# Half of the transfers into the mixing layout, those of the odd groups, issued from GpSimd's queue

## The chip, the cores and the metric

The kernel runs on one core of a Trainium2 chip. The metric is the device time of the whole program in microseconds. The kernel before was run three times: median 5122.05 us, lowest 5119.62, highest 5127.10. Times inside the program come from one profiled execution.

## The reference, cut to what matters

The reference takes x of shape (8, 512, 128), eight sequences of 512 tokens, through eight residual sublayers. The change touches the seventh alone: attention with 16 heads of 64, whose causal scores get a distance bias and a correction that a small network computes across the heads, for each pair of positions by itself:

```python
scores = jnp.einsum('bhid,bhjd->bhij', q, k) * scale
...
attn_t = jnp.transpose(scores, (0, 2, 3, 1))
kerple_t = jnp.broadcast_to(jnp.transpose(kerple, (1, 2, 0))[None], attn_t.shape)
combined = jnp.concatenate([attn_t, kerple_t], axis=-1)
hdn = jax.nn.gelu(jnp.dot(combined, w1) + b1, approximate=False)
refined = jnp.dot(hdn, w2) + b2
...
scores = scores + kerple[None] + refined
...
weights = jax.nn.softmax(scores, axis=-1)
out = jnp.einsum('bhij,bhjd->bhid', weights, v)
```

The network has 16 + 16 inputs (the heads' scores and their biases) and 32 hidden values, and 16 outputs.

## The kernel before, in words

Each engine has a stream of instructions of its own, written out by hand; they meet at semaphores. A loop over the eight sequences runs on every engine, and one pass through it takes about 640 us. SyncE (SP) has no arithmetic: its stream is transfers and waits.

In the seventh sublayer (`mixed_attention`) the 512 query rows are taken in four blocks, `ib` 0 to 3, of 128 rows. For one block:

- TensorE computes the raw scores of 16 heads, ScalarE copies them out of PSUM (line 644, counted by `e_evac`). They lie as 128 query rows on the partitions, with the heads behind one another.
- To mix across heads, the heads must lie on partitions. So 16 transfers bring them into the mixing layout: the transfer of group `g` (0 to 15) reads 8 partitions (8 query rows), 16 heads and `width(ib, g)` columns, and writes 128 partitions (8 rows x 16 heads) of that width. Width is `128 * ib + 32 * (g // 4 + 1)`: 32 to 128 columns in block 0, 416 to 512 in block 3, in float32. Line 363 issues all 16 from SP's queue. The groups fall into four quarters, and each quarter has one semaphore, `e_dma[g // 4]`. From group 4 on the target overlaps what the previous block still uses, so SP waits ahead of group 4: for `e_vp` (projection of the values) in block 0, for `e_pv` (the previous block's product of weights and values, line 1445) in the others.
- `mix(n)` on TensorE multiplies a group with the first matrix (line 1401, two halves) once its quarter has landed. VectorE adds the table part of the hidden values (line 1008), ScalarE takes the gelu (line 656), TensorE multiplies with the second matrix (line 1417). Meanwhile GpSimd adds the bias table to the group in place, once the first mixing has read it (line 486, counted by `e_fk`), and VectorE joins the two and takes the row maximum (line 1022, counted by `e_fin`).
- TensorE's order is mix(0), mix(1), and then for each group the first mixing of group g + 2, followed by the second of group g. The second mixing of group n waits for `e_gelu` of n and for `e_fin` of group n - 2, since the two share a PSUM bank.
- GpSimd also sets the columns beyond the width to zero with four memsets per quarter (line 482), ahead of groups 0, 4 and 8.
- Softmax, transposes and the product with the values follow when all 16 groups are done.

Earlier in each sequence another sublayer spreads its queries and keys with transfers of one shape (line 323, 64 pieces of 1 KB), of which some are issued from SP's queue and ten from GpSimd's; TensorE waits for them ahead of line 1219, and line 1264 is a wait whose value depends on the sequence. Semaphores in the list `cleared` are set back at the end of each sequence by SP; others, such as `b_spread_pool`, count on through all sequences.

Of the kernel before, what the change touches and what calls it, by code (L numbers as in the profile page):

```python
# [28 lines left out]
TT = T // P  # L29
# [24 lines left out]
QROWS = P // E_HEADS  # L54
STEP = 32
TABLE = T + STEP
GROUPS = P // QROWS
# [27 lines left out]
def build(nc, x, w_a, w_f, w_b, w_c, w_d, w_e, w_proj, rows, out, last=8):  # L85
# [3 lines left out]
    with ctx:  # L89
# [4 lines left out]
        def sem(name):  # L94
            return ctx.enter_context(nc.semaphore(name))
# [114 lines left out]
        sequence_go = sem("sequence_go")  # L210
        x_loaded = sem("x_loaded")
        b_spread_pool = sem("b_spread_pool")
        out_stored = sem("out_stored")
        setup_act = sem("setup_act")
        setup_dve = sem("setup_dve")
# [45 lines left out]
        e_vp, e_vs, e_sc, e_evac = seq_sem("e_vp"), seq_sem("e_vs"), seq_sem("e_sc"), seq_sem("e_evac")  # L261
        e_dma = [seq_sem(f"e_dma{q}") for q in range(4)]
        e_zero = seq_sem("e_zero")
        e_m1, e_hadd, e_gelu, e_m2 = seq_sem("e_m1"), seq_sem("e_hadd"), seq_sem("e_gelu"), seq_sem("e_m2")
        e_fk, e_fin, e_nmx, e_exp = seq_sem("e_fk"), seq_sem("e_fin"), seq_sem("e_nmx"), seq_sem("e_exp")
        e_ptc_act = seq_sem("e_ptc_act")
        e_tp, e_ptc, e_pv, e_div = seq_sem("e_tp"), seq_sem("e_ptc"), seq_sem("e_pv"), seq_sem("e_div")
# [13 lines left out]
        def width(ib, g):  # L281

            return P * ib + STEP * (g // 4 + 1)
# [13 lines left out]
        def raw_scores(ib):  # L297

            return REGIONS[ib % 2].rearrange("p (h j) -> p h j", h=E_HEADS)
# [5 lines left out]
        def mixed(ib, g, lo, hi):  # L305

            at = T * (4 * (3 - g // 4) + g % 4)
            return REGIONS[(ib + 1) % 2][:, at + lo:at + hi]
# [19 lines left out]
        @block.sync  # L329
        def _(sp):  # L330
            def load_x(b):
                sp.dma_start(x_in, x[bass.ds(b, 1)].rearrange("o (t p) d -> p (o t) d", p=P)).then_inc(x_loaded, 16)

            def sequence(b, load_next):

                sp.dma_start(proj, w_proj[:, :]).then_inc(e_w, 16)
                if last >= 3:

                    sp.wait_ge(b_ones, 1)  # L340
                    for which, part, prod in SPREAD:
                        sp.wait_ge(b_split, 3 * which + part + 1)
                        spread(sp, 0, which, part, prod).then_inc(b_spread_even, 16)
                    for which, part, prod in SPREAD[POOL_SPREADS:]:
                        spread(sp, 1, which, part, prod).then_inc(b_spread_odd, 16)

                    for ib in range(TT):
                        sp.wait_ge(b_mTs, ib + 1)
                        for a in range(2):
                            at = 64 * a + B_ROWS  # L350
                            sp.dma_start(b_qs[at:at + 3, :, P * ib:P * (ib + 1)],
                                         b_maxT[24 * a:24 * a + 24, ib % 2, :]).then_inc(b_mrows[ib % 2], 16)
                if last >= 7:
                    for ib in range(TT):

                        sp.wait_ge(e_evac, 16 * (ib + 1))
                        for g in range(GROUPS):
                            if g == 4 and ib == 0:
                                sp.wait_ge(e_vp, 8)
                            if g == 4 and ib:  # L360
                                sp.wait_ge(e_pv, 2 * ib)
                            n = width(ib, g)
                            sp.dma_start(mixed(ib, g, 0, n),  # L363
                                         raw_scores(ib)[QROWS * g:QROWS * (g + 1), :, 0:n]).then_inc(e_dma[g // 4], 16)
                if last >= 7:

                    sp.wait_ge(front_done, 4)
                    for s in cleared_early:
                        sp.sem_clear(s)
                    sp.wait_ge(e_pv, 2 * TT)  # L370
                    sp.wait_ge(e_w, 16)
                else:
                    sp.wait_ge(x_done, 1)
                if load_next:
                    load_x(b + 1)
                sp.wait_ge(x_done, 1)
                sp.dma_start(out[bass.ds(b, 1)].rearrange("o (t p) d -> p (o t) d", p=P), X[:, :, :]).then_inc(out_stored, 16)
                if last < 7:
                    sp.wait_ge(e_w, 16)
                sp.wait_ge(sequence_ended, 4)  # L380
                for s in cleared:
                    if last < 7 or s not in cleared_early:
                        sp.sem_clear(s)
                sp.sem_inc(sequence_go, 1)

            sp.sem_inc(out_stored, 1)
            load_x(0)
            sp.dma_start(row_tile[:, :], rows[:, :]).then_inc(rows_loaded, 16)
            for g in PARTS:
                sp.dma_start(weight_tiles[g][:, :], weights_in[g][:, :]).then_inc(w_loaded[g], 16)  # L390
            if B > 1:
                with sp.Fori(0, B - 1) as b:
                    sequence(b, True)
            sequence(B - 1, False)
            sp.wait_ge(out_stored, 16 * B + 1)

        @block.gpsimd
        def _(pool):
# [25 lines left out]
            with pool.Fori(0, B) as b:  # L425
# [35 lines left out]
                if last >= 7:  # L461
                    pool.drain().then_inc(front_done, 1)
                    ln(8)
                    for n in range(16):
                        pool.wait_ge(e_rope, n + 1)
                        dst = QT if n % 2 == 0 else KT
                        pair = tmp[:, 2 * (n % 2):2 * (n % 2) + 2, :]
                        nc.gpsimd.tensor_tensor(dst[:, n // 2, :], pair[:, 0, :], pair[:, 1, :], ALU.add).then_inc(e_add, 1)  # L468
                    for ib in range(TT):
                        for g in range(GROUPS):  # L470
                            n = GROUPS * ib + g
                            w = width(ib, g)
                            if g % 4 == 0 and g < 12:

                                if g == 0 and ib:
                                    pool.wait_ge(e_dma[3], 64 * ib)
                                if g == 4 and ib == 0:
                                    pool.wait_ge(e_vp, 8)
                                if g == 4 and ib:
                                    pool.wait_ge(e_pv, 2 * ib)  # L480
                                for g4 in range(g, g + 4):
                                    ins = nc.gpsimd.memset(mixed(ib, g4, w, P * (ib + 1)), 0.0)
                                ins.then_inc(e_zero, 1)
                            pool.wait_ge(e_m1, n + 1)
                            f = mixed(ib, g, 0, w)
                            nc.gpsimd.tensor_tensor(f, f, e_bias_table[:, table_at(ib, g):table_at(ib, g) + w],  # L486
                                                    ALU.add).then_inc(e_fk, 1)
# [592 lines left out]
        def _(pe):  # L1080
# [15 lines left out]
            for half in range(2):  # L1096
                w = W["e_mix_kerple"][:, P * half:P * (half + 1)]
# [250 lines left out]
                    if tt % 2:  # L1348
                        ins.then_inc(y_psum, 1)

            def mixed_attention():
                feature_layout(7, XN)
                pe.wait_ge(xT_ready, 16)
                pe.wait_ge(e_w, 16)
# [36 lines left out]
                for ib in range(TT):  # L1391
                    def mix(n):

                        g = n % GROUPS
                        pe.wait_ge(e_dma[g // 4], 64 * (ib + 1))
                        if g == 0 and ib:
                            pe.wait_ge(e_x, ib)
                        if n >= 2:
                            pe.wait_ge(e_hadd, n - 1)
                        for half in range(2):  # L1400
                            ins = mm(PS[:, 2 + 2 * (n % 2) + half, 0:width(ib, g)], W["e_mix_scores"][:, P * half:P * (half + 1)],  # L1401
                                     mixed(ib, g, 0, width(ib, g)), start=True, stop=True)
                        ins.then_inc(e_m1, 1)
# [52 lines left out]
            with pe.Fori(0, B) as b:  # L1456
                linear_attention()
                if last >= 2:
                    mixture(0, 2)
                if last >= 3:  # L1460
                    causal_attention(b)
                if last >= 4:
                    mixture(1, 4)
                if last >= 5:
                    phase_memory()
                if last >= 6:
                    adapted_linear(6)
                if last >= 7:
                    pe.drain().then_inc(front_done, 1)
                    mixed_attention()  # L1470
                if last >= 8:
                    adapted_linear(8)
                pe.drain().then_inc(sequence_ended, 1)
                pe.wait_ge(sequence_go, b + 1)
# [134 lines left out]
```

## Time and profile before

| | us |
|---|---|
| median of three runs | 5122.05 |
| profiled execution, first to last instruction (span) | 5114.0 |
| TensorE matmuls busy | 3947.9 (77%) |
| VectorE busy | 2357.7 (46%) |
| ScalarE busy | 1703.0 (33%) |
| GpSimd busy | 979.2 (19%) |

The profile's own time is its span; the runs' median lies 8.05 us above it, which is what lies around the first and the last instruction. "PE" is TensorE's matmuls, "PEld" its weight loads, "DVE" VectorE, "ACT" ScalarE, "POOL" GpSimd, "SP" SyncE. A "q" behind a name means the engine's sequencer or queue, and L363 is line 363. An arrow in brackets behind an instruction gives the engine's idle time before it and what ended it. Names such as arena and mixed_scores are tiles: the two regions in which scores and mixing layout change places from block to block, so that blocks 0 and 2 move mixed_scores<-arena and blocks 1 and 3 arena<-mixed_scores.

### The profile page before, as it was taken

The page shows a single profiled execution, that of the slowest core. Times are in us where ns is not written, and L with a number is a line of the kernel's source. Part 1 is how long each engine was busy: PE and PEld are TensorE (multiplying, and loading weights), DVE is VectorE, ACT ScalarE, POOL GpSimd, SP SyncE. Part 2 cuts the span into 40 slices and gives each one's busy share as a digit, 9 for nine tenths or more (in the row PEclk, how much of TensorE's full clock was granted, in tenths as well). Part 3 has the DMA queues.
Part 4 walks back from the last instruction along what each step waited for, and adds up shares of the span by engine and source line. Part 5 has one row for each costly group of instructions (what it writes and reads, how often), then busy time and mean ns, then how long its engine had stood idle before and what let it go on. Part 6 is the DMA issues. An engine that isn't in the chain of part 4 may idle for free.

```text
span 5114.0 us, 56000 instructions
## 1 busy us (share of the span) xinstructions
PE 3947.9 (77%) x19664; PEld 2230.5 (44%) x19664; DVE 2357.7 (46%) x6344; ACT 1703.0 (33%) x3857; POOL 979.2 (19%) x1385
## 2 busy tenths in 40 slices
PE   4688867788677886778866888678886788867888
PEld 2435444354443544435444354443443444434444
DVE  3463534635346443454434544346444454444543
ACT  1224412244122441224412344123441235313253
POOL 1031210311103111032110321104211041110411
PEclk8777977789778897788967889678896788967888
DMA  2101200011000210002100011000110001110011
GB/s 89 14 0 33 39 26 14 0 38 33 26 14 1 41 31 26 14 1 40 30 26 14 3 38 31 26 14 6 36 32 27 10 6 36 32 30 7 6 36 32
DMA packets 94033, 121.90 MB, mean 24 GB/s; under 512 B 22049, under 2 KB 86561, under 8 KB 92322
## 3 DMA queue, kind: packets, MB, share of 16 engines
q1 hardware_dynamic: 89890, 112.72, 10.2%
q0 software_dynamic: 3840, 5.27, 0.6%
q8 instruction: 174, 2.85, 0.2%
q14 instruction: 129, 1.06, 0.1%
HBM read 31.57 MB, written 2.10 MB: 7 GB/s over the span
## 4 chain that ended last, share of the span: by engine, by line
PE 49%; DVE 13%; issue 12%; SPq 8%; ACT 8%; DMA 6%; POOL 3%; POOLq 0%; DVEq 0%; ACTq 0%
SPq L363 7%; PE banks L1401 7%; PE banks L1417 3%; PE banks L1383 3%; PE banks L1445 3%; PE banks L1195 3%; PE banks L1362 2%; PE banks L1363 2%; DMA arena<-mixed_scores 2%; PE banks L1189 2%; DMA e_values<-arena 2%; DMA mixed_scores<-arena 2%; PE banks L1248 2%; PE banks L1236 1%; PE banks L1104 1%
## 5 line engine op out<-in xcount | busy, mean ns | idle before, releaser
L656 ACT ACTIVATE e_hidden<-e_hidden 128x448 f32<-128x448 f32 (+15 forms) x512 | 335.3, 656 | 743.2 <-DVE e_hidden L1008 742.5
L416 POOL TENSOR_TENSOR rstd<-var_plus_eps,constants 128x4 f32<-128x4 f32 x80 | 81.4, 1017 | 2102.0 <-DVE var_plus_eps L766 2102.0
L1008 DVE TENSOR_TENSOR e_hidden<-banks,e_hidden_table 128x448 f32<-128x448 f32 (+15 forms) x512 | 369.0, 721 | 179.1 <-PE banks L1401 177.3
L1401 PE MATMUL banks<-arena,weights_e 128*128 128x256 f32 (+7 forms) x1024 | 364.4, 484 | 57.7 <-DMA arena<-mixed_scores 56.4
L1417 PE MATMUL banks<-e_hidden,weights_e 128*64 128x32 f32 (+15 forms) x2048 | 368.7, 445 | 43.2 <-ACT e_hidden L656 41.3
L486 POOL TENSOR_TENSOR arena<-arena,weights_e 128x160 f32<-128x160 f32 (+7 forms) x256 | 199.3, 778 | 852.2 <-PE banks L1401 851.6
L1401 PE MATMUL banks<-mixed_scores,weights_e 128*128 128x128 f32 (+7 forms) x1024 | 307.0, 438 | 37.4 <-DMA mixed_scores<-arena 31.8
L1104 PE MATMUL banks<-weights_a,x_normed 128*128 128x128 f32 x256 | 78.8, 459 | 286.2 <-DVE x_normed L770 286.2
L1048 DVE TENSOR_TENSOR x<-banks,x 128x128 f32<-128x128 f32 x32 | 9.3, 292 | 595.5 <-PE banks L1452 595.5
L1219 PE MATMUL banks<-e_values,mixed_scores 128*128 128x512 bf16 (+3 forms) x512 | 159.3, 330 | 159.3 <-DMA e_values<-arena 151.7
L1401 PEld LDWEIGHTS banks<-arena,weights_e 128*128 128x128 f32 x1024 | 175.2, 195 | 233.5 <-issue 147.1
L905 DVE TENSOR_REDUCE row_max<-banks 128x1 f32<-128x512 f32 (+3 forms) x512 | 215.1, 483 | 130.6 <-PE banks L1221 128.0
L486 POOL TENSOR_TENSOR mixed_scores<-mixed_scores,weights_e 128x32 f32<-128x32 f32 (+7 forms) x256 | 141.1, 551 | 632.9 <-PE banks L1401 632.9
L529 ACT ACTIVATE x_normed_feature<-banks 128x256 f32<-128x256 f32 x144 | 53.0, 379 | 626.3 <-PE banks L1104 619.6
L590 ACT ACTIVATE arena<-banks 128x512 f32<-128x512 f32 (+3 forms) x512 | 213.1, 437 | 133.8 <-PE banks L1238 122.0
L1401 PEld LDWEIGHTS banks<-mixed_scores,weights_e 128*128 128x128 f32 x1024 | 192.8, 240 | 142.6 <-issue 53.7
L1022 DVE CUSTOM_DVE_ANT_0 arena<-banks,arena 128x160 f32<-128x160 f32 (+7 forms) x256 | 129.8, 507 | 224.6 <-PE banks L1417 224.6
L1383 PE MATMUL banks<-arena 64*128 64x384 f32 (+3 forms) x1024 | 209.0, 531 | 25.2 <-POOL arena L468 8.8
L1417 PEld LDWEIGHTS banks<-e_hidden,weights_e 128*64 128x64 f32 x2048 | 113.4, 151 | 255.5 <-issue 160.9
L1433 PE MATMUL banks<-weights_a,arena 128*128 128x128 f32 x768 | 159.1, 365 | 81.6 <-DVE arena L1037 50.8
L1022 DVE CUSTOM_DVE_ANT_0 mixed_scores<-banks,mixed_scores 128x32 f32<-128x32 f32 (+7 forms) x256 | 95.6, 373 | 232.1 <-PE banks L1417 210.0
L1445 PE MATMUL banks<-mixed_scores,e_values 128*64 128x128 f32 x1536 | 183.4, 402 | 6.5 <-ACT mixed_scores L666 6.5
(280 smaller groups left out, 7912.1 us busy)
## 6 DMA issues: line engine op xcount, KB each, us to landing
mixed_scores<-w_proj_dram SPq DMA_DIRECT2D x8, 2560.0 KB, 10.3
arena<-mixed_scores SPq DMA_DIRECT2D x32, 256.0 KB
arena<-mixed_scores SPq DMA_DIRECT2D x32, 240.0 KB
arena<-mixed_scores SPq DMA_DIRECT2D x32, 224.0 KB
arena<-mixed_scores SPq DMA_DIRECT2D x32, 208.0 KB
mixed_scores<-arena SPq DMA_DIRECT2D x32, 192.0 KB
mixed_scores<-arena SPq DMA_DIRECT2D x32, 176.0 KB
mixed_scores<-arena SPq DMA_DIRECT2D x80, 64.0 KB
```

The lines of the kernel that those rows point to most:

```text
L363: sp.dma_start(mixed(ib, g, 0, n), raw_scores(ib)[QROWS * g:QROWS * (g + 1), :, 0:n]).then_inc(e_dma[g // 4], 16)
L486: nc.gpsimd.tensor_tensor(f, f, e_bias_table[:, table_at(ib, g):table_at(ib, g) + w], ALU.add).then_inc(e_fk, 1)
L590: A(b_pT[:, n % 8, 0:w], PS[:, 4 + n % 2, 0:w], ACT.Exp, scale=B_SCALE).then_inc(b_exp, 1)
L656: A(hid, hid, ACT.Gelu).then_inc(e_gelu, 1)
L905: V_.tensor_reduce(mx[:, h:h + 1], PS[:, n % 3, 0:P * (ib + 1)], AX.X, ALU.max).then_inc(b_max, 1)
L1008: V_.tensor_tensor(e_hidden[:, n % 2, :, 0:w], PS[:, k:k + 2, 0:w], e_hidden_table[:, :, at:at + w], ALU.add).then_inc(e_hadd, 1)
L1022: V_.tensor_tensor_reduce(out=f, in0=PS[:, 6 + n % 2, 0:w], in1=f, scale=1.0, scalar=-3e38, op0=ALU.add, op1=ALU.max, accum_out=mx[:, g:g ...
L1219: mm(PS[:, n % 3, 0:P * (ib + 1)], b_qs[:, blk, P * ib:P * (ib + 1)], b_ks[:, 8 * (h % 2) + blk, 0:P * (ib + 1)], start=True, stop=False)
L1383: mm(PS[:, score_bank(h), 0:w], QT[at:at + 64, h // 2, P * ib:P * (ib + 1)], KT[at:at + 64, h // 2, 0:w], start=True, stop=True).then_inc( ...
L1401: ins = mm(PS[:, 2 + 2 * (n % 2) + half, 0:width(ib, g)], W["e_mix_scores"][:, P * half:P * (half + 1)], mixed(ib, g, 0, width(ib, g)), st ...
L1417: ins = mm(PS[at:at + 64, 6 + n % 2, 0:width(ib, g)], W["e_mix_back"][:, P * half + at:P * half + at + 64], e_hidden[:, n % 2, half, 0:wid ...
L1445: ins = mm(o, V[:, jb, 2 * c + a, :], probs_T(ib)[:, jb, :, 2 * c + a], start=jb == 0, stop=jb == ib)
```

## The change

SP's loop takes only the even groups, with the semaphores it had. GpSimd gets a loop of its own ahead of its old work in each block: it waits until all raw scores are copied, issues the transfers of groups 1 and 3, waits at group 5 for what SP waits for at group 4, and issues 5, 7, 9, 11, 13 and 15. They count on new semaphores, one for each quarter, which aren't set back, so TensorE's new wait has a value that depends on the sequence `b`; its old wait expects half of the count. GpSimd's wait ahead of the memsets of group 0 is now for the first mixings of the block before (`e_m1`).

```diff
+        e_dma_odd = [sem(f"e_dma_odd{q}") for q in range(4)]
...
                         sp.wait_ge(e_evac, 16 * (ib + 1))
-                        for g in range(GROUPS):
+                        for g in range(0, GROUPS, 2):
                             if g == 4 and ib == 0:
                                 sp.wait_ge(e_vp, 8)
                             if g == 4 and ib:
...
                     for ib in range(TT):
+                        pool.wait_ge(e_evac, 16 * (ib + 1))
+                        for g in range(1, GROUPS, 2):
+                            if g == 5 and ib == 0:
+                                pool.wait_ge(e_vp, 8)
+                            if g == 5 and ib:
+                                pool.wait_ge(e_pv, 2 * ib)
+                            w = width(ib, g)
+                            pool.dma_start(mixed(ib, g, 0, w),
+                                           raw_scores(ib)[QROWS * g:QROWS * (g + 1), :, 0:w]).then_inc(e_dma_odd[g // 4], 16)
                         for g in range(GROUPS):
...
                                 if g == 0 and ib:
-                                    pool.wait_ge(e_dma[3], 64 * ib)
+                                    pool.wait_ge(e_m1, GROUPS * ib)
...
-            def mixed_attention():
+            def mixed_attention(b):
...
-                        pe.wait_ge(e_dma[g // 4], 64 * (ib + 1))
+                        pe.wait_ge(e_dma[g // 4], 32 * (ib + 1))
+                        pe.wait_ge(e_dma_odd[g // 4], b * (32 * TT) + 32 * (ib + 1))
...
-                    mixed_attention()
+                    mixed_attention(b)
```

## Rows read from the trace of the kernel before

**Rows 1.** Waits of TensorE over the span: us in total, times, longest.
```profile
PE banks L1401 <- DMA arena<-mixed_scores: 56.4, 42, 2.5
...
PE banks L1401 <- DMA mixed_scores<-arena: 31.8, 32, 1.7
```

**Rows 2.** The page's chain that ended last, shares of the span by line.
```profile
SPq L363 7%; PE banks L1401 7%; PE banks L1417 3%; PE banks L1383 3%; PE banks L1445 3%; PE banks L1195 3%; PE banks L1362 2%; PE banks L1363 2%; DMA arena<-mixed_scores 2%; PE banks L1189 2%; DMA e_values<-arena 2%; DMA mixed_scores<-arena 2%; PE banks L1248 2%; PE banks L1236 1%; PE banks L1104 1%
```

**Rows 3.** TensorE's timeline, first sequence, blocks 0 to 3: start us, us.
```profile
402.98 1.11 PE L1401 MATMUL banks<-mixed_scores,weights_e 128*128 128x64 f32 x4 [1.00 <-DMA mixed_scores<-arena]
...
445.64 2.27 PE L1401 MATMUL banks<-arena,weights_e 128*128 128x160 f32 x12 [1.40 <-DMA arena<-mixed_scores]
450.10 0.92 PE L1401 MATMUL banks<-arena,weights_e 128*128 128x192 f32 x4 [0.60 <-DMA arena<-mixed_scores]
...
500.82 3.39 PE L1401 MATMUL banks<-mixed_scores,weights_e 128*128 128x288 f32 x12 [1.56 <-DMA mixed_scores<-arena]
507.81 1.34 PE L1401 MATMUL banks<-mixed_scores,weights_e 128*128 128x320 f32 x4 [1.16 <-DMA mixed_scores<-arena]
...
576.35 6.04 PE L1401 MATMUL banks<-arena,weights_e 128*128 128x416 f32 x12 [2.19 <-DMA arena<-mixed_scores]
587.37 1.77 PE L1401 MATMUL banks<-arena,weights_e 128*128 128x448 f32 x4 [1.68 <-DMA arena<-mixed_scores]
599.26 1.07 PE L1401 MATMUL banks<-arena,weights_e 128*128 128x480 f32 x2 [1.51 <-DMA arena<-mixed_scores]
```

**Rows 4.** Line 363, windows 409 to 500 and 500 to 640: ns min/median/max, first and last start.
```profile
L363 SPq DMA_DIRECT2D arena<-mixed_scores x16: 597/1043/1955, 439.3 to 456.0; - x16
...
L363 SPq DMA_DIRECT2D arena<-mixed_scores x16: 597/2802/3816, 562.1 to 600.5; - x16
L363 SPq DMA_DIRECT2D mixed_scores<-arena x10: 1307/1736/2623, 500.2 to 516.9; - x10
```

**Rows 5.** Busy us (instructions) of PE, PEld, DVE, ACT, POOL; clock, DMA share, GB/s.
```profile
157.00:163.00 6.00, 0.76 (x4) 0.45 (x4) 4.71 (x8) 0.60 (x1) 4.52 (x9) 0.73 0.71 114
...
171.00:176.00 5.00, 0.00 (x0) 0.00 (x0) 0.00 (x0) 0.00 (x0) 0.00 (x0) 0.50 0.59 69
...
500.00:520.00 20.00, 16.86 (x68) 8.25 (x68) 9.86 (x24) 5.68 (x8) 7.16 (x17) 1.00 0.47 94
576.00:604.00 28.00, 24.45 (x70) 9.30 (x72) 13.46 (x24) 7.56 (x9) 9.28 (x18) 0.94 0.44 87
```

**Rows 6.** Line 323 over the span: ns min/median/max; the last row is GpSimd's alone.
```profile
L323 SPq DMA_DIRECT2D e_values<-arena x64: 613/613/672, 160.0 to 4602.6; - x64
...
L323 POOL DMA_DIRECT2D mixed_scores<-arena x48: 562/562/771, 155.7 to 4596.7; - x48
...
DMA to landing us min/median/max: 3.3/4.7/12.0
```

**Rows 7.** GpSimd's groups by shape, window 440 to 640: busy us, mean ns, idle.
```profile
L482 POOL MEMSET arena<- 128x96 f32 x4 | 0.5, 178 | 0.0
```

**Rows 8.** GpSimd's groups by shape over the span: additions in blocks 3 and 1.
```profile
L486 POOL TENSOR_TENSOR arena<-arena,weights_e 128x416 f32<-128x416 f32 x32 | 29.4, 920 | 379.7 <-PE banks L1401 379.7
...
L486 POOL TENSOR_TENSOR arena<-arena,weights_e 128x160 f32<-128x160 f32 x32 | 14.9, 467 | 203.6 <-PE banks L1401 203.0
```

**Rows 9.** VectorE's groups over the span: busy us, mean ns, idle before.
```profile
L1022 DVE CUSTOM_DVE_ANT_0 arena<-banks,arena 128x160 f32<-128x160 f32 (+7 forms) x256 | 129.8, 507 | 224.6 <-PE banks L1417 224.6
```

**Rows 10.** SP's issue behind the wait, blocks 0 and 1 (chain), 2 and 3 (timeline).
```profile
398.64 0.60 SPq L363
...
441.61 1.20 SPq L363
...
497.32 0.72 SPq L363 DMA_DIRECT2D mixed_scores<-arena  x1
...
572.22 1.19 SPq L363 DMA_DIRECT2D arena<-mixed_scores  x1
```

**Rows 11.** The sequencer instruction of line 1264, TensorE: ns min/median/max.
```profile
L1264 PEldq FUSED_REGOPS  x8: 42/42/42, 178.1 to 4614.4; - x8
```

## The prediction

> **What bounds the kernel now.** I read the waits of TensorE first. Its matmuls of line 1401, the first mixing of the scores, idle 56.4 + 31.8 = 88.2 us until a score transfer has landed [rows 1]. That is 11.0 us in each of eight sequences and all that transfers on time could give back. The chain that ended last agrees: the issues of line 363 on SP's queue are its largest entry, 7% [rows 2]. TensorE's timeline in the first sequence then shows where the waits lie: 1.00 us in block 0, 1.40 and 0.60 in block 1, 1.56 and 1.16 (and once more 1.16, no row) in block 2, 2.19, 1.68 and 1.51 in block 3 [rows 3]. Each stands at the first group of a quarter, because a quarter's four transfers share a semaphore.
>
> Why are they late? SP's issue takes 0.60 us in block 0 [rows 10], but has a median of 1.04 us in block 1, 1.74 in block 2 and 2.80 in block 3 [rows 4]. A fixed cost would not grow with bytes: from block 1 on, the queue is held back by its own transfers. So a second queue helps by an earlier issue only in blocks 0 and 1; in 2 and 3, where 9.3 of the 12.3 us of the first sequence lie, it must raise the rate.
>
> **Does a second queue raise the rate?** The kernel already has one stage in which SP and GpSimd issue the same transfers side by side (line 323, 64 pieces of 1 KB). With both, the DMA share is 0.71 at 114 GB/s, later with SP's alone 0.59 at 69 [rows 5]. 0.71 is above one half, and the rate is 1.65 times. The stages differ (there 8 partitions are written, here 8 are read), so I take this as direction: block 3 needs little, its last three quarters (4 x 128 rows of 1792, 1920 and 2048 bytes, 2.95 MB) are used up in 31 us without waits (3 x (599.26 - 587.37 - 1.51) [rows 3]), thus 95 GB/s against 87.
>
> The Trainium skill speaks both ways here. 
>
> **What moves to GpSimd.** Eight issues in each block, two at once and six behind the wait for e_vp or e_pv (g == 5). A GpSimd issue takes 0.56 us at 64 pieces, where SP's takes 0.61 [rows 6]. Here a transfer has 128 pieces, one for each partition written, which no row shows for GpSimd. Bounds: 0.56 us (pieces cost nothing, as on SP: 0.61 for 64, 0.60 for 128 [rows 6, 10]) and twice that, 1.13 us. I take the middle, 0.85, as software that writes pieces should pay for some of it. That it is held back like SP's is rival 2. Six issues so take 5.1 us (3.4 to 6.8). From issue to landing GpSimd's transfers take 3.3 us at least, 4.7 in the median [rows 6].
>
> Behind the issues GpSimd has its old work queued: four memsets of 0.18 us [rows 7], then the additions of line 486, 0.47 us each at the 160 columns of block 1 and 0.92 at the 416 of block 3 [rows 8], some 0.7 in block 2 between them, for which VectorE's line 1022 waits (0.5 us with its wake-up [rows 9]), and for that TensorE: the second mixing of group 2 needs the finished group 1, and follows the first mixing of group 4. Block by block, from the moment at which the wait ends, which SP's first issue behind it shows (in block 1 it follows the one of 441.61, which ends at 442.8) [rows 10]:
>
> Block 0: release at 398.6. Issues until 403.8, memsets 0.5, two additions 0.5, finish 0.4: 405.2. TensorE reached this point at 402.98 + 1.11 = 404.1 [rows 3]. Cost 1.1 us, and 0.2 for group 7, which lands at 400.3 + 3.3 at best, some tenths behind 402.98: +1.3 (0 to +2.8). The old wait of 1.00 stays.
>
> Block 1: release at 442.8, issues until 447.9, memsets 0.7, additions 1.0, finish 0.5: 450.1, against 450.10 + 0.92 = 451.0 now. The first quarter can start 1.40 us sooner, the second waits no more; of these 2.0 us 0.9 are left (2.0 to -0.8).
>
> Block 2: release at 497.3, finished group 1 at 497.3 + 5.1 + 0.7 + 1.4 + 0.5 = 505.0. Without the first two waits TensorE needs it at 507.81 - 1.16 - 1.56 + 1.34 = 506.4. Covered; the cover breaks at 1.1 us for an issue. All 3.9 us are gained.
>
> Block 3: release at 572.2, finished group 1 at 572.2 + 5.1 + 0.7 + 1.8 + 0.7 = 580.5; TensorE is there only at 587.37 - 1.68 - 2.19 + 1.8 = 585.3. All 5.4 us are gained, if the rate rises to 95 GB/s.
>
> **Small terms.** TensorE gets one wait more for each first mixing, 512 in all, against a value that depends on the sequence. The like of it at line 1264 is a register operation of 42 ns [rows 11], and it stands in the sequencer while the array is at work on the matmuls before; I cost it at nothing. Uncovered it would be 512 x about 0.1 = 51 us; that cover would be gone if the sequencer ran without lead. GpSimd's changed wait at g == 0 (e_m1 for e_dma[3]) was long met. SP's queue loses half of its issues, and nothing behind them there is urgent.
>
> **Sum.** Of the 88.2 us, the 8 x 1.0 of block 0 stay: 80. Off go 8 x 1.3 for block 0 and 8 x 1.1 for what block 1 keeps: 61, I say 60. Span 5114.0 - 60 = 5054; the median of the runs lies 8.05 us above the span, so **5062 us**. With 0.56 us an issue nearly all of 80 to 88 comes: 5034. With 1.13: 80 - 22 (block 0) - 22 (block 1) - 3 (block 2) = 33, so 5089.
>
> **Rival 1, no higher rate.** The engines or the source partitions are the limit, not the queue. Then blocks 2 and 3 keep their waits, block 1 gains 0.9, block 0 costs 1.3: +0.4 us a sequence, +3, and some waits longer as GpSimd's transfers land later: 5125 to 5135, I say 5130. For it: 94 GB/s with 0.47 is not far below what the other stage reached; against it the share above one half.
>
> **Rival 2, slower: GpSimd is held back in its issues as SP is.** Place: the six issues ahead of the first addition. Price with SP's own medians 0.60, 1.04, 1.74, 2.80 us: finished group 1 at 451.2 in block 1 (+0.2), 510.4 in block 2 (+1.2 against 509.2, third wait of 1.16 absorbed), 572.2 + 16.8 + 3.2 = 592.2 in block 3 (+3.0 against 589.2, the wait of 1.51 absorbed); block 0's is +0.2; of the 4.6 the two absorbed waits (2.7) come off, and 1.5 a sequence go on for what lands late from a queue that is served in turn with SP's: +3.4 a sequence, +27, **5149 us**, and much more if both queues are served in turn and each issue takes twice that. It decides from about 1.4 us for an issue in every block: there block 0 loses 4.4, block 1 2.4, and 2 and 3 give back 1.9 and 5.4, a sum of nothing. For it: in the double stage the landing of GpSimd's transfers stretches to 12.0 us, so they do queue; against it: with that backlog its issues still took 0.56 us.
>
> The Trainium skill has a second ground for this rival: "SBUF — State Buffer", 'The "DVE blocks DMA" trap (SWDGE)', says that GpSimd cannot write descriptors while VectorE holds the shared port. The trace does not show it in the issue: in the stretch 157 to 163 VectorE was busy 4.71 of 6 us and the issues kept 0.56 us [rows 5, 6].
>
> **Chances.** Forecast with its bounds (5034 to 5089, with partial rates up to 5112) 0.63; rival 1 0.16; rival 2 0.19; anything else 0.02. What a measurement of this kernel can tell from no change is about 0.2%, 10 us: faster (below 5112) 0.63, same 0.13, slower (above 5132) 0.24. The range must take rival 1 and the nearer half of rival 2: 5030 to 5150.
>
> **What the changed profile would show.** Line 1401's idle time on DMA falls from 88 to below 20 us; the DMA share in the stretches of blocks 2 and 3 rises above 0.5; GpSimd's issues take 0.6 to 1.1 us; a new wait of VectorE's line 1022 on GpSimd appears in blocks 0 and 1 alone. Rival 1 shows shares of 0.44 to 0.47 as before; rival 2 shows GpSimd issues above 1.4 us and TensorE's line 1417 waiting for VectorE's 1022 in blocks 2 and 3. The forecast is wrong too if the landing from GpSimd's queue takes so long (8 us and more) that the waits of line 1401 only change their transfer.

## The result, and the profile after

| | median us | against the kernel before, same chip |
|---|---|---|
| before | 5120.84 | |
| changed | 5150.18 | 1.0054, interval 1.0040 to 1.0068 |

The changed kernel is slower by 0.5%. The forecast was 5062 us, faster by 1.2%. The number of rival 2 (5149) is met, but its mechanism is not there, as the issues show first. The two issuing lines: GpSimd's over the whole span, then each one's six behind the wait in block 3 of the first sequence (ns min/median/max, first and last start; landings are GpSimd's, over the span):

```profile
L478 POOL DMA_DIRECT2D mixed_scores<-arena x128: 585/615/677, 391.9 to 4964.2; - x128
...
DMA to landing us min/median/max: 2.0/6.4/20.7
...
L478 POOL DMA_DIRECT2D arena<-mixed_scores x6: 592/622/647, 572.2 to 575.1; - x6
...
L364 SPq DMA_DIRECT2D arena<-mixed_scores x6: 597/3390/4083, 571.9 to 584.6; - x6
```

GpSimd's issues take 0.62 us and never more than 0.68: near my lower bound, and held back nowhere. SP's six take 3.39 us in the median where the sixteen of block 3 took 2.80 [rows 4]. GpSimd's six are queued within 3.5 us, while SP's are let through one by one over 17 us.

On the DMA side the forecast rise is there. Windows (busy us of PE, PEld, DVE, ACT, POOL; clock; DMA share; GB/s) of blocks 2 and 3:

```profile
500.00:510.00 10.00, 7.99 (x28) 3.76 (x28) 3.86 (x10) 2.52 (x4) 3.51 (x9) 0.83 0.82 147
...
576.00:590.00 14.00, 6.81 (x22) 2.73 (x21) 5.12 (x8) 3.59 (x4) 4.27 (x10) 0.91 0.89 131
```

The shares of 0.44 and 0.47 [rows 5] became 0.89 and 0.82, and the rates of 87 and 94 GB/s became 131 and 147 (the same two windows of the kernel before have 0.43 at 85 GB/s and 0.47 at 95). The share doubled, the rate rose by half. And yet TensorE waits. Its waits over the span (us, times, longest):

```profile
PE banks L1412 <- DMA arena<-mixed_scores: 68.1, 28, 7.3
...
PE banks L1412 <- DMA mixed_scores<-arena: 19.5, 10, 3.4
```

The sum for the transfers is 87.6 us where it was 88.2 [rows 1], but from 38 waits in place of 74, and the longest is 7.3 us. Where they stand, TensorE's timeline of the first sequence says:

```profile
402.74 0.82 PE L1412 MATMUL banks<-mixed_scores,weights_e 128*128 128x64 f32 x4 [1.81 <-DVE e_hidden L1018]
...
443.69 2.24 PE L1412 MATMUL banks<-arena,weights_e 128*128 128x160 f32 x12 [0.43 <-DVE x L1058]
...
505.55 2.47 PE L1412 MATMUL banks<-mixed_scores,weights_e 128*128 128x320 f32 x4 [2.01 <-DMA mixed_scores<-arena]
...
574.60 4.51 PE L1412 MATMUL banks<-arena,weights_e 128*128 128x416 f32 x12 [0.75 <-DMA arena<-mixed_scores]
589.59 3.35 PE L1412 MATMUL banks<-arena,weights_e 128*128 128x448 f32 x4 [7.19 <-DMA arena<-mixed_scores]
```

In blocks 1 to 3 the first mixings start sooner after the block before, and in block 3 nothing waits in front of the third quarter any more. In block 0 the wait of 1.00 us for a transfer [rows 3] has become one of 1.81 us on VectorE, once in each sequence (13.7 us in all), and VectorE had itself waited for GpSimd's first addition, which starts at 401.74 behind the six issues:

```profile
402.20 0.19 DVE L1032 CUSTOM_DVE_ANT_0 mixed_scores<-banks,mixed_scores 128x32 f32<-128x32 f32 x1 [2.61 <-POOL mixed_scores L496]
```

The largest wait is another: the second quarter of block 3 came 15.0 us after the first mixing (589.59 - 574.60), where it came 11.0 before [rows 3], after 7.19 us in which TensorE had nothing else to do. Which half was late? GpSimd's two issues of this quarter, in the window 571 to 573:

```profile
L478 POOL DMA_DIRECT2D arena<-mixed_scores x2: 592/600/607, 572.2 to 572.7; - x2
...
DMA to landing us min/median/max: 7.1/8.8/10.5
```

Groups 5 and 7 had landed by 572.7 + 10.5 = 583.2. TensorE went on waiting until 589.6 for groups 4 and 6, on SP's queue, while GpSimd's groups 9 to 15, which are wanted 10 and 20 us later, were moved beside them. What each queue moved from 576 to 588 (packets, MB, time of the packets as a share of 16 engines; q0 is GpSimd's, q1 SP's):

```profile
q0 software_dynamic: 498, 1.12, 76.5%
q1 hardware_dynamic: 249, 0.42, 16.4%
```

GpSimd's queue moved 2.6 times the bytes of SP's. Without the packets of a few bytes these are 237 packets of 4.7 KB in the mean against 232 of 1.8 KB: GpSimd's packets hold up to three of the 128 pieces, SP's one.

One more row belongs to it. The four matmuls at 589.59 take 3.35 us; the same four took 1.77 [rows 3]. The granted clock of the stretch around the wait (same columns as above):

```profile
583.00:595.00 12.00, 5.41 (x10) 1.93 (x11) 1.51 (x6) 0.90 (x1) 0.98 (x1) 0.72 0.68 129
```

and of the kernel before:

```profile
583.00:595.00 12.00, 10.32 (x34) 3.50 (x32) 6.44 (x13) 3.32 (x4) 4.29 (x9) 1.00 0.45 84
```

After the long wait the array ran at the lower of its two levels (1.2 in place of 2.4 GHz) for a part of the stretch. Summed by block, from the matmul records (mean of eight sequences; "ahead" from the last matmul of the block before to the first mixing, "mixing" from there to the end of the last second mixing, "waits" the idle times above 0.3 us in it, without the one ahead of it):

```
              before                    changed
block    ahead  mixing  waits      ahead  mixing  waits
  0        -     24.4    1.6         -     25.1    2.5
  1       1.31   24.8    1.8        0.48   24.7    1.7
  2       1.54   36.0    2.8        0.44   37.8    3.7
  3       2.25   49.2    4.5        0.83   53.8    8.6
```

Ahead of the mixings 3.4 us a sequence are gained; the mixings cost +0.7, -0.1, +1.8 and +4.6. The sum, 3.6 us, is 29 us in eight sequences: all but some tenths of 5143.5 - 5114.0. Most of it is waiting: in block 3 the waits in the mixing grew by 4.1 of the 4.6 us, in block 2 by 0.9 of the 1.8. The remaining 0.5 and 0.8 us are matmuls that took longer, where the granted clock was 0.72 (583 to 595) and 0.83 (500 to 510). The clock costs no more than that in block 3 because the kernel before has a stretch at the lower level there too: its first twelve matmuls took 6.04 us [rows 3] and take 4.51 now.

### The profile page after: what moved, and what is told of

It is laid out like the page before. It is cut to its first block, busy times and chain, and to the rows that moved or that the text cites. A ratio compares the mean times of both kernels' runs of the same rounds, so it can differ in the third digit from the quotient of the medians.

```text
span 5143.5 us, 56040 instructions
## 1 busy us (share of the span) xinstructions
PE 3951.8 (77%) x19664; PEld 2232.3 (43%) x19664; DVE 2361.5 (46%) x6344; ACT 1707.2 (33%) x3857; POOL 1132.2 (22%) x1641
## 3 DMA queue, kind: packets, MB, share of 16 engines
q14 instruction: 129, 1.06, 0.1%
## 4 chain that ended last, share of the span: by engine, by line
PE 55%; DVE 13%; issue 12%; DMA 8%; ACT 7%; POOL 4%; SPq 1%; POOLq 0%; DVEq 0%; ACTq 0%
PE banks L1412 10%; PE banks L1428 5%; DMA arena<-mixed_scores 4%; PE banks L1456 3%; PE banks L1393 3%; PE banks L1205 3%; PE banks L1372 2%; PE banks L1373 2%; PE banks L1199 2%; DMA e_values<-arena 2%; DMA mixed_scores<-arena 2%; PE banks L1258 2%; PE banks L1246 1%; PE banks L1229 1%; PE banks L1114 1%
## 5 line engine op out<-in xcount | busy, mean ns | idle before, releaser
L469 POOL TENSOR_TENSOR arena<-tmp 128x512 f32<-128x512 f32 x128 | 162.6, 1270 | 116.0 <-DVE tmp L1008 116.0
```

## The experiments

TensorE's waits follow in each run what is issued on which queue; the edits are shown without those lines.

**Fewer issues ahead.** Groups 9, 11, 13 and 15 stay on GpSimd, but behind its additions.

```diff
-                        for g in range(1, GROUPS, 2):
+                        for g in range(1, GROUPS // 2, 2):
...
                                                     ALU.add).then_inc(e_fk, 1)
+                            if g in (0, 2, 4, 6):
+                                odd(9 + g)
```

> The changed kernel, but GpSimd issues only groups 1, 3, 5 and 7 ahead of its additions; groups 9, 11, 13 and 15 follow behind the additions of groups 0, 2, 4 and 6. Theory A (crowding: GpSimd's six issues put the transfers of the last two quarters beside the second quarter's, and SP's groups 4 and 6 get the smaller share of the DMA engines): the second quarter of block 3 is complete by about 584 us of the trace in place of 589.6, the wait of 7.2 us in front of it shrinks below 2 us, TensorE's idle time on score transfers falls from 87.6 us to below 40, and the time falls below that of the kernel before: 5050 to 5085 us. Theory B (the additions late behind GpSimd's issues, or the added wait of TensorE): here two issues in place of six stand behind the wait, so at most block 0 gets its 0.7 us a sequence back: 5135 to 5150 us.

Measured: 5069.1 us, 0.9901 (0.9884 to 0.9919) of the kernel before. Its waits on transfers, and its timeline in block 3:

```profile
PE banks L1417 <- DMA arena<-mixed_scores: 29.6, 19, 3.3
...
PE banks L1417 <- DMA mixed_scores<-arena: 14.4, 11, 2.0
...
569.29 4.51 PE L1417 MATMUL banks<-arena,weights_e 128*128 128x416 f32 x12 [0.76 <-DMA arena<-mixed_scores]
579.92 1.77 PE L1417 MATMUL banks<-arena,weights_e 128*128 128x448 f32 x4 [2.84 <-DMA arena<-mixed_scores]
```

The second quarter comes 10.6 us after the first mixing, the four matmuls are back at 1.77 us, and 44 us of waits are left, a little over the 40 expected; the wait in front of the quarter is 2.84 us where less than 2 were expected. Only the order of issues on GpSimd differs between this and the changed kernel, and it is worth 80 us. It does not separate crowding from late additions by itself, as both shrink; the expected loss from additions was small, and the next runs look at it.

**GpSimd only in the first half.** SP issues 0, 2, 4, 6 and 8 to 15, GpSimd 1, 3, 5, 7.

```diff
-                        for g in range(0, GROUPS, 2):
+                        for g in [0, 2, 4, 6, *range(8, GROUPS)]:
...
-                        for g in range(1, GROUPS, 2):
+                        for g in range(1, GROUPS // 2, 2):
```

> The changed kernel, but GpSimd issues only groups 1, 3, 5 and 7 of each block and SP all the others, in order. Theory A (crowding): nothing of a later quarter runs beside groups 4 and 6 on GpSimd's queue, so their wait in block 3 shrinks below 2 us, and the last two quarters move at the rate of SP's queue alone (85 to 95 GB/s), with waits of 1 to 2 us each as before: 5060 to 5095 us. Theory B (late additions or added waits): 5135 to 5150 us. If GpSimd's queue slows down SP's transfers whatever is queued, the wait in block 3 stays above 5 us.

Measured: 5070.2 us, 0.9902 (0.9886 to 0.9919). The wait in front of the second quarter is 1.93 us:

```profile
578.66 1.77 PE L1413 MATMUL banks<-arena,weights_e 128*128 128x448 f32 x4 [1.93 <-DMA arena<-mixed_scores]
```

In this block no later quarter is waited for, though the third and fourth are on SP's queue alone. The waits of 1 to 2 us that were expected there did not come, because the rate of 85 to 95 GB/s did not hold either. From 576 to 592, with nothing of weight on GpSimd's queue:

```profile
576.00:592.00 16.00, 14.07 (x45) 4.68 (x44) 8.38 (x17) 5.50 (x6) 6.41 (x14) 1.00 0.46 117
```

That is 117 GB/s with a share of 0.46, where SP's queue had 0.44 to 0.47 at 87 to 94 GB/s in the kernel before [rows 5]. So SP's queue alone can be faster than in the kernel before, and above the 95 GB/s that the prediction asked of a second queue; what made it faster is not shown. The second queue is worth its 1% if GpSimd issues in the first half of a block alone.

**The added wait alone.** The kernel before, with the long met wait on a value that depends on `b` ahead of each first mixing.

```diff
                         pe.wait_ge(e_dma[g // 4], 64 * (ib + 1))
+                        pe.wait_ge(b_spread_pool, b * (POOL_SPREADS * 16) + POOL_SPREADS * 16)
```

> The kernel before with one wait more on TensorE ahead of each first mixing, against a value that depends on the sequence, on a semaphore that has long reached it; all transfers on SP. It measures the term that was costed at nothing. Theory A: hidden in the sequencer's lead, within 5 us of the kernel before (5121). Theory C (the sequencer has no lead to spare): 0.05 to 0.1 us each, 512 times: plus 25 to 50 us, which would be most of the loss.

Measured: 5121.3 us, 0.9998 (0.9986 to 1.0010). The term was rightly costed at nothing, within the 0.1% of the interval.

**Late additions, with tiny transfers.** All 16 score transfers on SP; GpSimd issues eight others of 128 x 4 bytes at the places of its odd groups. TensorE waits for them ahead of a block's last group.

```diff
+                        pool.wait_ge(e_evac, 16 * (ib + 1))
+                        for k in range(8):
...
+                            pool.dma_start(scratch[:, 8 * ib + k:8 * ib + k + 1], ident[:, k:k + 1]).then_inc(scratch_done, 16)
```

> The kernel before with all 16 score transfers on SP, and on GpSimd eight transfers of one column of 4 bytes on 128 partitions into a tile that nothing reads, at the places where the changed kernel issues the odd groups and behind the same waits. It measures the cost of GpSimd's issues ahead of its additions without their bytes. Theory A (crowding is the loss): issues of 0.6 us, 5.1 us or less until the additions start, block 0 loses up to 1 us a sequence, blocks 1 to 3 nothing: 5121 to 5131 us. Theory B (the late additions are the loss): about the changed kernel's 5150 us.

Measured: 5139.5 us, 1.0041 (1.0027 to 1.0056). Neither number. Its timeline, block 1:

```profile
447.79 2.27 PE L1412 MATMUL banks<-arena,weights_e 128*128 128x160 f32 x12 [3.08 <-DMA arena<-mixed_scores]
```

3.08 us for the first quarter, where it was 1.40 [rows 3]; in the mean of eight sequences 2.88 and 1.31. This quarter has landed before any addition of the block is due, and the next run, which delays the additions without them, has 1.37: it was the transfers of half a kilobyte that held up SP's of 80 KB. In block 3 the first mixing comes later too, but SP's later transfers were faster, 106 GB/s from 576 to 604 where it was 87 [rows 5], and the mixing took 47.0 us in place of 49.2. The run mixed two causes, and a cleaner one was needed.

**Late additions, clean.** Eight memsets of 128 x 512 in place of the issues, nothing on the DMA engines. A memset takes 0.53 us in the mean, an issue 0.62.

```diff
+                            settle(nc.gpsimd.memset(scratch[:, :], 0.0))
```

> The kernel before, all transfers on SP, and on GpSimd eight memsets of 128 x 512 (estimate 0.6 us each with their wait) where the changed kernel has its eight issues. It delays the additions as the changed kernel does and puts nothing on the DMA engines, which the run with the 4-byte transfers did (1024 small packets a block; there the first mixings came 1 to 1.6 us later than before). If late additions are a small term: block 0 loses about 0.6 us a sequence, the other blocks nothing: 5121 to 5130 us. If they are most of the 18 us that the 4-byte run cost: 5135 to 5142 us.

Measured: 5131.5 us, 1.0021 (1.0010 to 1.0031), 11 us by the ratio: just above what was expected of a small term, and well below the changed kernel. The mixing of block 0 takes 24.9 us (before 24.4), those of blocks 1 and 2 are within 0.2 of before, and that of block 3 takes 49.9 (49.2), for which I have no cause (single sequences of the kernel before lie between 48.5 and 49.9). VectorE's waits on GpSimd's addition, of this kernel and of the changed one:

```profile
DVE mixed_scores L1030 <- POOL mixed_scores L494: 37.3, 24, 2.5
```

```profile
DVE mixed_scores L1032 <- POOL mixed_scores L496: 38.4, 24, 2.6
```

The two are alike in it; the kernel before has 22.1 us in 16 waits. Late additions are thus a real term of about 0.2%, but the changed kernel is 1.5% behind the interleaved one.

**How much is queued.** The interleaved kernel with groups 9 and 11 ahead of the additions again: four issues behind the wait, between its two and the changed kernel's six.

```diff
-                        for g in range(1, GROUPS // 2, 2):
+                        for g in range(1, 12, 2):
...
-                            if g in (0, 2, 4, 6):
+                            if g in (4, 6):
                                 odd(9 + g)
```

> The interleaved kernel, but groups 9 and 11 are again issued ahead of the additions, so four issues stand behind the wait (six in the changed kernel, two in the interleaved one). Crowding scales with what GpSimd has queued beside groups 4 and 6: the second quarter of block 3 is complete some 3 us later than in the interleaved kernel, and the time lies between 5069 and 5150: 5085 to 5120 us. If the loss came with the very last groups (13 and 15) alone: 5065 to 5080 us.

Measured: 5122.5 us, 1.0009 (0.9999 to 1.0018), a little above the range.

```profile
588.51 3.35 PE L1417 MATMUL banks<-arena,weights_e 128*128 128x448 f32 x4 [4.96 <-DMA arena<-mixed_scores]
```

With two, four and six issues behind the wait, the wait in block 3 is 2.84, 4.96 and 7.19 us, and the ratios are 0.990, 1.001 and 1.005. In the mean of eight sequences SP's half of the quarter is complete 10.5, 12.5 and 14.5 us after the first mixing, while GpSimd's half stays at 8.7, 8.5 and 8.4: two transfers of GpSimd's more make SP's half 2.0 us later. The four matmuls behind it take 1.77 us after the first of these waits and 3.35 after the other two.

**Without block 3.** The changed kernel; in block 3 SP issues all 16.

```diff
-                        for g in range(0, GROUPS, 2):
+                        for g in range(0, GROUPS, 2 if ib < 3 else 1):
...
-                        for g in range(1, GROUPS, 2):
+                        for g in range(1, GROUPS if ib < 3 else 0, 2):
```

> The changed kernel with the split undone in block 3 alone, where SP issues all 16 again. By the stages of the two traces block 3 loses 4.6 us in its mixing and gains 1.4 ahead of it, the other blocks sum to plus 0.3 us a sequence: crowding as the cause gives 5118 to 5130 us, so nearly all of the loss is block 3's. If the loss were an even cost of the second queue, three quarters of it would stay: 5140 to 5146 us.

Measured: 5122.8 us, 1.0012 (0.9998 to 1.0026). Nearly all of the loss is block 3's.

**Swapped.** Even groups on GpSimd, odd ones on SP, else as changed.

> The changed kernel with the roles swapped: GpSimd issues the even groups, SP the odd ones, the rest as it was. Crowding by queue: SP's half of the second quarter, now groups 5 and 7, is the late one, complete 14 us or more after the first mixing of block 3 where GpSimd's half needs 8 to 9, and the time is again 5140 to 5158 us. If it lay in the groups (their source partitions), the even ones would stay late, now on GpSimd's queue, and the time could fall below 5130.

Measured: 5160.4 us, 1.0076 (1.0058 to 1.0095), a little above the range. SP's half of block 3's second quarter, now the odd groups, is complete 13.5 us after the first mixing, GpSimd's 8.0 us (means of eight sequences, from the semaphores' last increments); 14 or more and 8 to 9 were expected. So it is the queue and not the groups.

**The urgent quarter on GpSimd.** GpSimd issues 1, 3, 4, 5, 6, 7, SP 0, 2 and 8 to 15, all behind the same waits.

```diff
-                        for g in range(0, GROUPS, 2):
-                            if g == 4 and ib == 0:
+                        for g in [0, 2, *range(8, GROUPS)]:
+                            if g == 8 and ib == 0:
...
-                        for g in range(1, GROUPS, 2):
+                        for g in (1, 3, 4, 5, 6, 7):
```

> GpSimd issues groups 1, 3 and, behind the wait, the whole second quarter (4, 5, 6, 7), nothing later; SP issues 0, 2 and, behind the same wait, 8 to 15. If GpSimd's queue gets the larger share of the DMA engines whatever stands in it, the urgent quarter is now on the favoured side: although SP's eight later transfers run beside it, it is complete less than 10.5 us after the first mixing of block 3 (the interleaved kernel's figure for SP's half), and the time is 5055 to 5080 us. If the shares are equal and it was only the amount queued that crowded groups 4 and 6 out, SP's later transfers now do the crowding: complete after 12 us or more, 5090 to 5130 us.

Measured: 5176.4 us, 1.0096 (1.0070 to 1.0122), worse than all others and above both ranges.

```profile
577.78 4.51 PE L1415 MATMUL banks<-arena,weights_e 128*128 128x416 f32 x12 [0.83 <-DMA arena<-mixed_scores]
592.14 3.36 PE L1415 MATMUL banks<-arena,weights_e 128*128 128x448 f32 x4 [6.57 <-DMA arena<-mixed_scores]
```

The quarter comes 14.4 us after the first mixing, late as the second alternative has it. But the shares are not equal: from 576 to 585 GpSimd's queue moved 0.64 MB and SP's 0.33, from 585 to 592 it was 0.28 and 0.73 MB. GpSimd's queue did get the larger share at first, and that was not enough for a whole quarter of 0.92 MB. Of the 1.98 MB that were moved from 576 to 592, 1.06 were SP's groups 8 and on, which are not urgent. That they crowded out GpSimd's 4 to 7, as GpSimd's 9 to 15 did SP's 4 and 6, fits, but it is not shown: no run has four transfers behind each other on GpSimd's queue with nothing beside them, which might be as slow.

**A version that beats both, tried further.** The interleaved kernel, with the wait for the previous block's product only where the target is still in use (group 12 in block 1, 8 in block 2, 4 in block 3).

```diff
-                            if g == 4 and ib:
+                            if ib and g == 4 * (4 - ib):
                                 sp.wait_ge(e_pv, 2 * ib)
...
-                            if g == 5 and ib:
+                            if g == 5 and ib == 3:
```

> The interleaved kernel, with the waits for the previous block's product moved to the quarter whose target that block still uses: SP waits ahead of group 12 in block 1, 8 in block 2 and 4 in block 3, GpSimd at group 5 in block 3 only. The interleaved kernel still waits 0.4 and 1.3 us at the first two quarters of block 2; the second should go: 8 x 1.3 = 10 us less than 5069, 5055 to 5065 us. If the earlier transfers of the second quarter crowd out the first one instead, the first wait grows and the time stays at 5065 to 5075.

Measured: 5068.6 us, 0.9891 (0.9874 to 0.9907): not to be told from the interleaved kernel. The mixing of block 2 fell from 36.5 to 34.3 us, that is the expected gain and more; in block 1 the start of the first mixing went from 0.44 to 1.07 us behind the block before, which fits the alternative named in the expectation, that the second quarter crowds the first one. These two leave a gain of 1.6 us a sequence, which the measured time does not show; where it goes is open.

## Why the prediction was wrong

- **What bounds the kernel** held: SP's issues are late because its queue is held back by its transfers, and 88 us hang on it. The interleaved kernel is 52 us faster than the kernel before, with 44 us of these waits left.
- **The rate.** Right in direction, and low: I asked for 95 GB/s and it was 131. The premise that only a second queue can raise it is not right: SP's alone moved 117 GB/s with the same share of engines.
- **GpSimd's issue** at 0.62 us, where I took 0.85 between 0.56 and 1.13: the number of pieces costs nearly nothing.
- **Block 0** was to cost 1.3 us a sequence and cost 0.7. The issues are shorter, and the old wait of 1.00 us for a transfer did not stay beside the new one: the wait of 1.81 us on VectorE took its place. The release to the first addition took place as worked out, with that issue time. **Block 1** was to gain 0.9 and gained 0.8 + 0.1.
- **Blocks 2 and 3, the step that failed:** "All 5.4 us are gained, if the rate rises to 95 GB/s", and the same for block 2. It asks when *all* bytes have moved and takes for granted that they move in the order in which they are wanted. On one queue they did. On two, each queue is in order by itself (the last three quarters of block 3 are complete 14.5, 22.9 and 26.2 us after the first mixing on SP's, 8.4, 16.5 and 20.5 on GpSimd's), but nothing orders one against the other: six transfers of GpSimd's, issued within 3.5 us, ran beside groups 4 and 6 of SP's, and from 576 to 588 GpSimd's queue got 2.6 times the bytes. In block 3 all 16 transfers were complete 26.2 us after the first mixing in place of 33.1, and the second quarter after 14.5 in place of 10.9 (means of eight sequences). With the four later ones of the six issued behind the additions, the second quarter was complete after 10.5 and the time 1% below the kernel before.
- **What stands behind it:** a wait of 7.2 us in place of two of 1.7 and 1.5, and then the lower clock, with matmuls that take 0.8 us longer in block 2 and, net, 0.5 in block 3. I had no term for the clock.
- **Small terms.** The added wait is nothing, shown. The late additions cost about 0.2% where they were tried alone. The 8.05 us from the span to the median are not what lies around the first and the last instruction: in the changed kernel that is 1.75 us (5145.25 against 5143.5), and the rest is the distance of one profiled execution from the median. No term hangs on it.
- **Rival 1** (no higher rate) is refuted by the shares and the rates. **Rival 2** gave 5149 by a sum of other things: its issues would have been above 1.4 us and were 0.62. The last sentence of the prediction, on long landings that only change the transfer on which line 1401 waits, came nearest, but it looked at GpSimd's transfers, and it was SP's that were late. Of the signs, the idle time on transfers was to fall below 20 us and stayed at 87.6, and VectorE's new wait on GpSimd shows in block 0 and not in block 1.

The rule of "DMA: Bandwidth & Descriptors" in the Trainium skill, section "Issuing engines are not separate DMA queues", that a second issuer saves only issue time is not borne out here: with both queues at work the rate was 131 and 147 GB/s, with SP's alone 87 and 94, and 117 in the run with GpSimd in the first half. The section "Queues, rings and completion order" of the same page says that each DMA engine takes turns between the queues that have work for it, packet by packet, and that completion need not follow the order of issue. The runs with two, four and six issues agree with this: each more that is queued on the other side makes SP's half later. So do the packets of 576 to 588: 237 and 232, nearly as many on each queue, and the larger ones on GpSimd's. That their size is why GpSimd's queue got more was not tried and stays open.

## What to carry to other kernels

A second queue raised the rate of transfers that kept less than half of the DMA engines busy; look at the DMA share and ask whether it could rise. But a queue is also an order. When work is split over two queues, let each issue only what is wanted next, and put later issues behind work that marks the progress (here behind an addition of the group before); here the queue that took its six issues in 3.5 us ran ahead of the one that was held back. Work out for each consumer when *its* bytes come, not when all have come.

## What was not expected of the hardware

- GpSimd's issue costs 0.56 us with 64 pieces and 0.62 with 128; SP's took between 0.60 and 4.08 us in block 3 of the changed kernel, with a median of 3.39 beside GpSimd's transfers where it was 2.80 without them.
- The two queues did not share evenly: 1.12 MB from GpSimd's and 0.42 MB from SP's in the same 12 us.
- SP's queue alone, at a DMA share of 0.44 to 0.47 each time, moved 87 GB/s in block 3 of the kernel before, 106 with the tiny transfers ahead, 117 with GpSimd in the first half. The share does not tell the rate, and why it differs is open.
- Eight transfers of 128 x 4 bytes a block, 4 KB in all, lengthened the wait for SP's first quarter in block 1 from 1.40 to 3.08 us. That run cost 0.41%, the one that only held GpSimd as long 0.21%.
- A wait of TensorE's has a price beyond its length: behind 4.96, 6.57 and 7.19 us of it, four matmuls took 3.35 us in place of 1.77, and behind the 2.01 us of block 2 2.47 in place of 1.34 [rows 3]; behind the 2.84 us of the interleaved kernel they took 1.77. So the length alone does not decide it.
